# A split mask wait, dummy matmuls in the last tile's chain, and the first expert's ranks in two steps

**Profiler page.** One profiled execution on the slowest core, in us unless ns is written; L12 is line 12 of the kernel. 1 busy time (PEld: TensorE's weight loads), 2 busy tenths in 40 slices (PEclk: granted clock), 3 DMA queues, 4 the chain that ended last, 5 costly groups with the idle time before them and its releaser, 6 DMA issues.

```text
span 123.6 us, 4386 instructions; the slowest of 8 cores (122.3 to 123.6 us)
## 1 busy us (share of the span) xinstructions
PE 103.4 (84%) x1795; PEld 84.6 (68%) x1795; DVE 77.8 (63%) x265; ACT 54.0 (44%) x124; POOL 33.6 (27%) x86
## 2 busy tenths in 40 slices
PE   0389988899999789979993643899999999999971
PEld 0368768778877377766882432558988998999960
DVE  5837496749675385984615152557878879879331
ACT  4534587162755525617468224506324334333410
POOL 6320660321472202041242416400033033033210
PEclk9999999999999999999999655559999999999999
DMA  3880000165227881525000000000000000000001
GB/s 98 213 234 7 0 5 0 21 204 144 73 43 220 260 277 61 149 78 211 5 0 0 0 5 0 0 0 0 5 3 5 0 0 5 0 0 5 0 3 42
DMA packets 2611, 7.35 MB, mean 59 GB/s; under 512 B 416, under 2 KB 928, under 8 KB 2592
## 3 DMA queue, kind: packets, MB, share of 16 engines
q1 hardware_dynamic: 2448, 7.07, 19.2%
q10 hardware_dynamic: 144, 0.01, 0.1%
HBM read 6.95 MB, written 0.13 MB: 57 GB/s over the span
## 4 chain that ended last, share of the span: by engine, by line
PE 70%; DVE 15%; issue 6%; ACT 5%; POOL 1%; DVEq 0%; POOLq 0%; ACTq 0%
PE bank L653 9%; PE bank L634 8%; PE bank L709 7%; PE bank L883 6%; PE bank L871 6%; DVE maxima L1025 6%; PE bank L623 4%; PE bank L843 4%; PE bank L688 3%; PE bank L638 3%; PE bank L913 3%; PE bank L897 3%; PE bank L593 2%; ACT probs L483 2%; PE bank L829 2%
## 5 line engine op out<-in xcount | busy, mean ns | idle before, releaser
L1025 DVE TENSOR_REDUCE maxima<-bank 128x1 f32<-128x384 f32 (+3 forms) x44 | 26.0, 636 | 14.3 <-PE bank L638 14.3
L483 ACT ACTIVATE probs<-bank 128x512 f32<-128x512 f32 (+1 forms) x44 | 21.1, 563 | 15.4 <-PE bank L653 15.4
L348 POOL TENSOR_SCALAR_AFFINE_SELECT probs<-probs 128x512 f32<-128x512 f32 x16 | 9.9, 635 | 37.8 <-ACT probs L483 37.8
L653 PE MATMUL bank<-q_sets,k_kinds 32*128 32x128 f32 x320 | 15.4, 288 | 2.1 <-DVE q_sets L1034 1.1
L1139 DVE SCALAR_TENSOR_TENSOR beats<-bank,affinity,later 128x512 bf16<-128x512 f32 (+3 forms) x32 | 15.7, 546 | 1.4 <-PE bank L804 1.4
L653 PEld LDWEIGHTS bank<-q_sets,k_kinds 32*128 32x128 f32 x320 | 12.7, 185 | 4.5 <-DVE q_sets L1034 2.1
L634 PE MATMUL bank<-k_kinds,q_sets 32*128 32x256 f32 (+3 forms) x128 | 14.8, 450 | 0.3 <-issue 0.2
L709 PE MATMUL bank<-probs,v_sb 128*32 128x128 f32 x320 | 10.3, 274 | 2.2 <-POOL probs L348 2.1
L709 PEld LDWEIGHTS bank<-probs,v_sb 128*32 128x32 f32 x320 | 8.6, 110 | 2.8 <-POOL probs L348 2.2
L566 ACT ACTIVATE x_exp<-bank,modulate 128x128 f32<-128x128 f32 x8 | 3.7, 458 | 15.6 <-PE bank L843 15.6
L420 POOL CAST y_parts<-y 128x64 bf16<-128x64 f32 x7 | 1.7, 236 | 29.8 <-DVE y L1185 29.8
(11 more groups left out here) (140 smaller groups left out, 171.5 us busy)
## 6 DMA issues: line engine op xcount, KB each, us to landing
weights<-in_expert_w SPq DMA_DIRECT2D x8, 640.0 KB, 4.7
rope_sb<-in_rope SPq DMA_DIRECT2D x2, 256.0 KB, 5.6
x_sb<-in_x SPq DMA_DIRECT2D x1, 256.0 KB, 2.7
attn_sb<-in_attn_w SPq DMA_DIRECT2D x1, 256.0 KB, 5.1
wmod_sb<-in_wmod SPq DMA_DIRECT2D x1, 256.0 KB, 6.0
wmod_sb<-in_wmod SPq DMA_DIRECT2D x1, 128.0 KB, 3.5
attn_sb<-in_attn_w SPq DMA_DIRECT2D x1, 128.0 KB, 5.2
out_x<-result SPq DMA_DIRECT2D x1, 128.0 KB, 1.7
```

The source lines that it names most:

```text
L348: last = pool.affine_select(out=w, in_=w, compare_op=ALU.is_ge, fill=0.0, base=0, pattern=[[0, RT], [1, 128]], channel_multiplier=-1)
L483: act.activation(probs[:, u % 4, i, 0:width(u)], bank[:, bank_of("exp", u, i), 0:width(u)], ACT.Exp, scale=SCALE).then_inc(free[bank_of("e ...
L653: last = pe.matmul(at[:, slot, kt * 128:(kt + 1) * 128], k_kinds[rt, j // 2, kt * 128:(kt + 1) * 128], q_sets[rt, j, t * 128:(t + 1) * 128 ...
L1025: dve.tensor_reduce(maxima[:, u % 2, first:first + 120 * (len(sets) - 1) + 1:120], score_bank("max", u, i), AX.X, ALU.max).then_inc(free[b ...
```

**Timings so far.**

- time, median of 3 runs: 125.69 us (125.54 to 132.87)
- profiled execution: its own time, span of the slowest core: 125.38 us, 123.6 us
- spans of the eight cores: 122.3 to 123.6 us
- mean granted TensorE clock of that core: 0.945
- PE, DVE, ACT, POOL busy: 103.4, 77.8, 54.0, 33.6 us
- chain that ended last: PE 70%, DVE 15%, issue 6%, ACT 5%, POOL 1%

**Computes.**

```python
h = layernorm(x) * (1 + ca) + sa                 # x: 4 x 512 x 128
x = x + ga * attention(h)                        # 16 heads of 8, rope, causal softmax, Wo
h = layernorm(x) * (1 + cb) + sb
# experts choose tokens: 8 experts, 128 tokens each
affinity = softmax(h @ gate_w.T, -1)             # 512 x 8
gating, idx = top_k(affinity.T, 128)             # per expert
y = (silu(h[idx] @ w_gate.T) * (h[idx] @ w_up.T)) @ w_down.T
x = x + gb * zeros.at[idx].add(gating * y)
```

**Modification.**

`weigh` first waits for the unit's exponentials, goes over key tiles on the outside, and waits for the mask only ahead of the last key tile, the only one that the mask writes. Seven groups of dummy matmuls (256 columns each) stand between the links of the last tile's chain, each group in a bank of its own. The first expert's comparison of tiles 0 to 2 with each other, and the counts for them, are made before the last tile's logits are there; behind its softmax one transpose, four compares 128 wide and one count tile are left. The five large dummies (512 columns) stand behind that transpose. One-hot tiles are announced one by one, and the gather waits for each. The second expert's transposes come ahead of the first gather, the transposes of the residual (`turn_halves`) behind it.

```diff
-                8: [("centred", 0), ("heads", 1)], 9: [("route", 0), ("normed", 1)], 10: [("project", 1)]}
-TAIL = [("heads", 2), ("centred", 1), ("normed", 2), ("route", 1), ("project", 2), ("centred", 2), ("route", 2)]
+                8: [("centred", 0), ("heads", 1)], 9: [("route", 0), ("normed", 1)], 10: [("project", 1), ("warm", 0)]}
+TAIL = [("warm", 1), ("heads", 2), ("centred", 1), ("warm", 2), ("normed", 2), ("route", 1), ("warm", 3), ("project", 2),
+        ("warm", 4), ("spread", 0), ("centred", 2), ("warm", 5), ("route", 2), ("count", 0), ("warm", 6)]
+
+DUMMIES = (5, 2, 2, 2, 3, 2, 5)
...
# ScalarE
-            act.wait_ge(halves_turned, 1)
-            act.copy(x2_halves[:, :], bank[:, 4, 0:S // 2]).then_inc(halves_ready, 1)
...
             take_gathered(0)
+            act.wait_ge(halves_turned, 1)
+            act.copy(x2_halves[:, :], bank[:, 4, 0:S // 2]).then_inc(halves_ready, 1)
...
# TensorE: weigh
-                    pe.wait_ge(masked, u + 1)
-                    for n, j in enumerate(sets):
-                        column = (j // 2 - pairs) * 128
-                        for kt in range(t + 1):
+                    for i in range(RT):
+                        when_read(pe, "exp", u, i)
+                    for kt in range(t + 1):
+                        if kt == t:
+                            pe.wait_ge(masked, u + 1)
+                        for n, j in enumerate(sets):
+                            column = (j // 2 - pairs) * 128
                             for i in range(RT):
...
# TensorE: finish
+                elif name == "warm":
+                    for n in range(DUMMIES[g]):
+                        last = pe.matmul(bank[:, k, 0:256], ident_b[:, :], ident_b[:, :].unsqueeze(1).to_broadcast([128, 2, 128]),
+                                         start=True, stop=True)
+                        if n == 0:
+                            last.then_inc(free[k], 1)
+                elif name == "spread":
+                    pe.wait_ge(aff_ready, 2)
+                    for t in range(T - 1):
+                        last = pe.transpose(tiles_of(k)[:, t, :], affinity[:, t, 0:1].to_broadcast([128, 128]), ident[:, :])
+                elif name == "count":
+                    pe.wait_ge(consts, 4)
+                    pe.wait_ge(beats_early, 1)
+                    for j in range(T - 1):
+                        count_tile(bank[:, k, j:j + 1], 0, j)
...
+            def finish_first_ranks():
+                pe.wait_ge(aff_ready, 3)
+                pe.wait_ge(beats_early, 1)
+                pe.transpose(tiles_of(bank_of("spread", 0))[:, T - 1, :], affinity[:, T - 1, 0:1].to_broadcast([128, 128]),
+                             ident[:, :]).then_inc(aff_spread, 1)
...
# TensorE: gather
-                pe.wait_ge(onehot_ready, e + 1)
...
                 for t in range(T):
+                    pe.wait_ge(onehot_ready, T * e + t + 1)
                     for n in range(PARTS):
...
# TensorE: between the chain and the experts
+            finish_first_ranks()
+            warm_up(WARM_UP[2], bank_of("warm", 6))
+            pe.wait_ge(beats_ready, 1)
+            count_tile(bank[:, bank_of("count", 0), T - 1:T], 0, T - 1).then_inc(full[bank_of("count", 0)], 1)
+            last_ranks = (bank_of("spread", 0), bank_of("count", 0))
             for k in range(ROTATING):
+                if k not in last_ranks:
+                    pe.wait_ge(free[k], TOTAL[k])
+            spread_affinity(1)
+            for k in last_ranks:
                 pe.wait_ge(free[k], TOTAL[k])
-            pe.wait_ge(aff_ready, 3)
-            spread_affinity(0)
+            gather(0)
             turn_halves()
-            warm_up(WARM_UP[2], 3)
-            count(0)
-            spread_affinity(1)
-            gather(0)
...
# VectorE
             centre(2)
+            def compare(t, first, end, count_to):
+                return dve.scalar_tensor_tensor(
+                    out=beats[:, 0, t, (first - t) * 128:(end - t) * 128],
+                    in0=bank[:, bank_of("spread", 0), first * 128:end * 128], scalar=affinity[:, t, 0:1],
+                    in1=later[:, (first - t) * 128:(end - t) * 128], op0=ALU.is_le, op1=ALU.mult, accum_out=count_to)
...
+            when_full(dve, "spread", 0)
+            for t in range(T - 1):
+                last = compare(t, t, T - 1, beaten_early[:, t:t + 1])
+            last.then_inc(beats_early, 1)
             take_logits(2)
+            dve.wait_ge(beats_early, 1)
+            dve.tensor_tensor(fixed_early[:, :], after[:, :], beaten_early[:, :], ALU.subtract).then_inc(rank_steps, 1)
             take_affinity(2)
...
+            for t in range(T):
+                last = compare(t, T - 1, T, beaten[:, 0, t:t + 1])
+            last.then_inc(beats_ready, 1)
...
+            dve.tensor_tensor(rank[:, 0, :], bank[:, bank_of("count", 0), 0:T], fixed[:, 0, :],
+                              ALU.add).then_inc(free[bank_of("count", 0)], 1)
+            when_read(dve, "count", 0)
+            for t in range(T):
+                dve.tensor_scalar(onehot[:, 0, t, :], slot_number[:, :], rank[:, 0, t:t + 1], None,
+                                  ALU.is_equal).then_inc(onehot_ready, 1)
...
-            rank_tokens(0)
-            place_tokens(0)
             rank_tokens(1)
```

More of the change, by code:

```diff
@@ L202, in build @@
         beaten = sb("beaten", [128, E, T])
+        beaten_early = sb("beaten_early", [128, T])
+        fixed_early = sb("fixed_early", [128, T])
         fixed = sb("fixed", [128, E, T])
@@ L246, in build @@
             "aff_spread", "beats_ready", "counted", "rank_steps", "onehot_ready"))
+        beats_early, blank_count = sem("beats_early"), sem("blank_count")
         gathered, onehot_turned, gating_summed, gating_ready, x_exp_ready, onehot_t_ready = (sem(n) for n in (
@@ L761, in finish, with count_tile @@
                                          start=True, stop=True)
-                last.then_inc(full[k], 1)
+                elif name == "warm":
[13 more added lines that the diff above has]
+                        count_tile(bank[:, k, j:j + 1], 0, j)
+                if name != "count":
+                    last.then_inc(full[k], 1)
+            def count_tile(out_column, e, j):
+                for i in range(j + 1):
+                    last = pe.matmul(out_column, beats[:, e % 2, i, (j - i) * 128:(j - i + 1) * 128], ones_b[:, :],
+                                     start=(i == 0), stop=(i == j))
+                return last
+            def finish_first_ranks():
[3 more added lines that the diff above has]
+                             ident[:, :]).then_inc(aff_spread, 1)
             pe.wait_ge(in_bits, 16)
@@ L824, in count @@
                 pe.wait_ge(beats_ready, e + 1)
-                if e:
-                    pe.wait_ge(rank_steps, 2 * e)
+                if e >= 2:
+                    pe.wait_ge(rank_steps, 2 * e - 1)
                 for j in range(T):
[L828 to L831, removed]
+                    last = count_tile(bank[:, 1, j:j + 1], e, j)
                 last.then_inc(counted, 1)
             def gather(e):
-                pe.wait_ge(onehot_ready, e + 1)
                 if e == 0:
@@ L946, in _ @@
             dve.memset(maxima[:, :, :], 0.0).then_inc(blanks, 1)
+            dve.memset(beaten_early[:, :], 0.0).then_inc(blank_count, 1)
             dve.memset(v_sb[:, :, :, :], 0.0).then_inc(blanks, 1)
@@ L1124, in _ @@
             centre(2)
+            def compare(t, first, end, count_to):
[3 more added lines that the diff above has]
+                    in1=later[:, (first - t) * 128:(end - t) * 128], op0=ALU.is_le, op1=ALU.mult, accum_out=count_to)
+            dve.wait_ge(consts, 4)
+            dve.wait_ge(blank_count, 1)
+            when_full(dve, "spread", 0)
+            for t in range(T - 1):
+                last = compare(t, t, T - 1, beaten_early[:, t:t + 1])
+            last.then_inc(beats_early, 1)
             take_logits(2)
+            dve.wait_ge(beats_early, 1)
+            dve.tensor_tensor(fixed_early[:, :], after[:, :], beaten_early[:, :], ALU.subtract).then_inc(rank_steps, 1)
             take_affinity(2)
             dve.wait_ge(in_bits, 16)
-            dve.wait_ge(consts, 4)
             dve.wait_ge(aff_ready, 3)
+            dve.wait_ge(aff_spread, 1)
+            for t in range(T):
+                last = compare(t, T - 1, T, beaten[:, 0, t:t + 1])
+            last.then_inc(beats_ready, 1)
+            dve.wait_ge(rank_steps, 1)
+            dve.wait_ge(beats_ready, 1)
+            dve.tensor_tensor(fixed[:, 0, :], fixed_early[:, :], beaten[:, 0, :], ALU.subtract).then_inc(free[bank_of("spread", 0)], 1)
+            when_read(dve, "spread", 0)
+            when_full(dve, "count", 0)
+            dve.tensor_tensor(rank[:, 0, :], bank[:, bank_of("count", 0), 0:T], fixed[:, 0, :],
[4 more added lines that the diff above has]
+                                  ALU.is_equal).then_inc(onehot_ready, 1)
```

(15 more changed lines are left out.)

**Estimate beforehand.** Bound by waiting along a chain of small operations up to the first gate matmuls, not by an engine; 0.8 + 1.7 + 2.6 - 0.4 = 4.7 us, so 121.0 us from 125.69, range 119.8 to 123.9 us.

**Outcome.** Faster: a run takes 3.3% less time than it did.

The changed kernel takes 121.53 us (median of 4 runs, 121.33 to 124.11) where the kernel before took 125.75 beside it; the ratio is 0.9665, 95% interval 0.9642 to 0.9688. The profiled execution took 121.58 us with a span of 119.9 us, 3.7 us less than before.

The account below looks back on a forecast made before the run.

Parts of the forecast that it names:

- split mask wait: Last unit's weighing: three of four key tiles no longer wait for the 0.65 us mask; 0.8 us saved.
- a granted clock held up by the dummies: Last tile's chain up to the gate: dummies keep TensorE's clock from falling, 2.6 us; given 6 in 10.
- early compares in the way of the last logits: VectorE, ahead of the last logits: the compares made early cost 0.4 us.
- the links: Operations of the last tile's chain: their transposes and matmuls lose half at the higher clock, 1.0 us in all.
- the ranks: Last softmax to first expert's gate: one transpose left of four, narrow compares; about 5.5 us instead of 7.2, 1.7 us saved.
- the other case: Clock falls, half-speed dummies cost 0.2 us at each of six links, early compares 0.5 us: 124.6 us; within 2%: 0.21.

Follow-up runs that it names:

- second measurement: The changed kernel unaltered, measured again at another time against the kernel before: 122.73 us, ratio 0.9784.
- thicker dummies: The changed kernel with 12, 3, 6, 2, 7, 3 and 8 dummies per group instead of 5, 2, 2, 2, 3, 2 and 5: 122.06 us, ratio 0.968.

**Why the prediction was right.**

The prediction said 121.0 us, from a split mask wait (0.8 us), a shorter way from the last softmax to the first expert's gate (1.7 us), a granted clock held up by the dummies (2.6 us), and 0.4 us given back on VectorE for early compares in the way of the last logits. Measured were 121.53 us against 125.75, a ratio of 0.9665, and in a second measurement 122.73 us, a ratio of 0.9784. The gain came in the chain between the last score tile and the first gate matmul: from VectorE's first affinity product (tile 0's) to the gate 17.84 us before and 13.92 after in the mean of eight cores, 3.92 us less. No run shows the 2.6 us for the clock or the 0.4 us on VectorE, which were the author's estimates: the changed kernel's chain was 1.7 us shorter with the dummies than without them (13.92 against 15.60 us), and the early compares ended 0.04 to 0.40 us ahead of the last logits' matmul on every core, so nothing was given back.

**The main cause** is the new order behind the last softmax together with the granted clock of 1.00 there, kept on four of the eight cores. The stretch from the last affinity to the first gate matmul took 7.45 us before and 4.92 after, 2.5 of the 3.9 us. Both parts are needed. With the first expert's ranks and the order behind them put back, and all else kept, that stretch took 7.46 us and the kernel 125.9 us: nothing measurable was left of the gain in time, and 0.7 us in the mean core's span. Without the dummies between the links, the new order alone brought the stretch to 6.11 us, 1.3 of the 2.5 us; the other 1.2 came with the clock. Of the order, one part was tried alone: with only the residual's transposes moved, so that the five large dummies (512 columns each) and the count no longer waited for ScalarE's table load of 1.28 us and its copy, the stretch fell from 7.46 to 6.78 us. The work done ahead (one transpose and four narrow compares instead of four and wide ones) and the gather started tile by tile were not separated.

**The mask.** Predicted 0.8 us, measured 0.65: tile 0's affinity to the last weighing matmul went from 2.40 to 1.75 us on every core, and back to 2.40 with the wait put back alone. The prediction took three quarters of the 1.12 us weighing. But the weighing still runs whole (1.18 us) behind the exponential in the chain; what is saved is the way over GpSimd's mask: from the exponential's end to the weighing's start 0.14 us instead of 0.85.

**The dummies hold the clock: right, though not on every core.** TensorE's granted clock was 0.50 for 12.8 us per core of the chain before, and for 2.1 after. Without the dummies it fell to 0.50 on all eight cores between 68 and 72 us; with the dummies of the change it never fell in the chain on four cores (three in the second measurement); with about twice as many (41 for 21) in the same idle time it never fell there on any. That TensorE's activity decides here is shown by this row of doses: low for 11.1, 2.1 and 0.0 us per core. Taking the dummies out lengthened the chain by 1.7 us (15.60 against 13.92) and the mean core's span by 1.4 us.

**The sizes that were off.** For the links the author's estimate was that their transposes and matmuls would lose half, 1.0 us in all, and 0.4 us were given back for the early compares. The links lost 0.73 us (7.99 to 7.26): two transposes went from 0.68 us at a granted clock of 0.50 to 0.42 at 1.00, a single one from 0.45 to 0.30, so less than half of either went. The collision on VectorE did not come, but only just: on the slowest core the early compares ended at 74.20 us, the logits' matmul at 74.24, and on six of the eight cores the margin was 0.04 or 0.05 us. That the two slips cancel is luck.

**The step that was mis-sized** is the stretch behind the softmax. The prediction had 1.7 us for the ranks, and of the 2.6 us for the clock 1.6 were meant for this stretch, 3.3 us together; measured were 2.5 in the mean and 2.9 on cores that kept the clock at 1.00. For the ranks it counted 5.5 us with the clock as before; without dummies the stretch took 6.4 us on the slowest core, because the second expert's transposes (0.96 us) and a gather at 1.28 us instead of 0.84 stand in it. In the kernel before, the clock of the slowest core was back by the time of the gather: it was granted 0.58 from 82 to 83 us in the mean and 1.00 behind that, and the gather ran from 82.90 to 83.74 us. So the ranks and the order gave 1.3 us. For the clock the estimate was 1.6 us, and the mean was 1.2, as on four of the eight cores the granted clock was 0.50 again there. On the cores that kept it, four compares on VectorE (1.19 us) and their handovers end 0.24 us behind the large dummies, so that these stop mattering; 4.55 us is what such a core needs, found on all eight cores with the thicker dummies. The 2.13 us of the large dummies are five matmuls of 512 columns at a granted clock of 0.50, 0.427 us from start to start on the slowest core; at 1.00, on core 7, it is 0.216 us. Whether the large dummies still pay at all in the new order was not tried.

**A slip in the other case.** For a clock that falls as before, the prediction has six groups of dummies at 0.2 us and 0.5 us of compares on top of 123.2 us and writes 124.6; the sum is 124.9. It would be within 2% either way, and the case did not come.

**What the prediction left out** is that the time is that of the slowest of eight cores, which the chain alone doesn't choose. The slowest core of the first profile had idled 1.67 us in attention, and its clock was lost again between 75 and 76 us, just under the large dummies. And thicker dummies shortened the mean chain by another 0.4 us and kept every clock up in it, but the time was 122.06 us: the slowest core of the profiled execution had idled 1.38 us before 43.8 us and had the low clock behind that.

**What to carry to other kernels.**

Here small dependent operations followed each other across engines, and TensorE was granted 0.50 of its clock for 12.8 us per core; dummy matmuls in its idle slots brought that to 2.1 us, and whether there are enough of them is read from the granted clock of every core, not of one: it fell on four cores here and not on the other four. But with ScalarE's table load (1.28 us) in the chain, ahead of TensorE's part, the dummies left the stretch to the gate at 7.46 us: look first for what the chain waits for without need, here a table load and copy whose result nobody wanted yet, and work on three of four tiles that was ready 3.7 us earlier. On eight cores judge such a change by the stretch it touches, averaged over cores; the slowest core's time also holds idle times elsewhere.

**What the runs showed of the hardware.**

- TensorE idled in attention without a cause that the profile shows ("issue"), one to three times on every core of every profiled execution, 0.3 to 2.2 us each. The lengths differed from core to core, the places hardly did. All 81 such idle times of 0.25 us or more between 20 and 66 us, counted in the traces of eight cores in each of eight profiled executions, lie ahead of the same three matmuls in the program's order, about 122 matmuls apart (the 704th, 826th and 947th; the 707th, 829th and 952nd in the kernel before and the one with the mask wait back). Each ended 1.2 to 1.7 us after the end of a 16 KB transfer that the profile lists as "instruction" on DMA queue q8. That TensorE waits for its own program there is the author's guess; such transfers also occur without an idle time, and no run tried it. The idle of 1.38 us above fell into a time of full DMA share (1.02 from 42 to 44 us).
- Such an idle cost twice: behind that of 1.38 us the granted clock was 0.79 and then 0.50 in the next two stretches of 2 us, although TensorE was busy 1.98 and 2.00 us in them. It did not always: behind one of 1.68 us, on core 2 of the changed kernel's first profile, the clock stayed at 1.00.
- The time of a run minus the span of its slowest core was 1.7 to 1.8 us for the kernel before, the changed one and the one with thicker dummies, but 2.6 to 2.9 us without dummies, 2.0 to 2.9 with the mask wait back, 1.7 to 2.5 with the ranks back and 1.9 to 2.8 with the residual moved too. Up to 1.1 us more than before thus lies outside the first and last instruction of these kernels. It was not looked into; it is why the stretches, and not the times, carry the attribution.
